# Pacing a batch's sixteen row scatters by TensorE's products instead of issuing them in one run

**Trace summary.** How to read it: one execution, slowest core, us unless ns; L and a number is a source line. 1 busy time by engine, 2 the same in 40 slices (tenths; PEclk the granted TensorE clock), 3 DMA queues, 4 the chain that set the end, 5 groups by cost and what they waited for, 6 DMA issues and landing times.

```text
span 4484.1 us, 58111 instructions
## 1 busy us (share of the span) xinstructions
PE 3496.0 (78%) x20568; PEld 1606.0 (36%) x20569; DVE 2518.4 (56%) x5570; ACT 2099.1 (47%) x4547; POOL 892.6 (20%) x686
## 2 busy tenths in 40 slices
PE   3998989657779777797777987777378969788895
PEld 1343434223333333333333333332123424244574
DVE  3665657544357434664345652553387797885523
ACT  1665655335347454465444654356045535454121
POOL 1132322220200002100021000200343323110274
PEclk8998999879889898898888988989689989899898
DMA  4544435321431214202133021320423414113388
GB/s 139 162 146 124 132 106 173 91 76 32 115 75 28 67 41 112 71 22 68 49 104 76 17 73 52 99 63 16 130 85 96 117 39 121 39 54 99 103 203 223
DMA packets 329854, 407.63 MB, mean 91 GB/s; under 512 B 44008, under 2 KB 292264, under 8 KB 321307
## 3 DMA queue, kind: packets, MB, share of 16 engines
q1 hardware_dynamic: 277292, 346.96, 27.3%
q0 software_dynamic: 18432, 35.67, 3.4%
q10 hardware_dynamic: 33664, 19.53, 1.9%
HBM read 234.38 MB, written 158.14 MB: 88 GB/s over the span
## 4 chain that ended last, share of the span: by engine, by line
PE 50%; DVE 25%; issue 8%; DMA 5%; ACT 5%; POOL 3%; ACTq 2%; SPq 2%; another core or an unknown queue 1%; POOLq 0%; DVEq 0%
PE PSUM L767 13%; PE PSUM L730 9%; PE PSUM L745 9%; DVE M L997 7%; PE PSUM L676 6%; DVE M L1000 5%; PE PSUM L789 3%; DVE PSUM L1003 2%; PE PSUM L712 2%; ACT P L937 2%; DVE best L1339 2%; DVE XR L1342 2%; ACTq L553 1%; PE PSUM L775 1%; DMA ye_d<-P,lists 1%
## 5 line engine op out<-in xcount | busy, mean ns | idle before, releaser
L937 ACT ACTIVATE P<-PSUM 128x512 f32<-128x512 f32 (+2 forms) x3520 | 1573.9, 503 | 905.3 <-PE PSUM L745 547.2
L997 DVE TENSOR_REDUCE M<-PSUM 128x1 f32<-128x768 f32 (+4 forms) x1006 | 1010.2, 1046 | 810.4 <-PE PSUM L730 794.0
L730 PE MATMUL PSUM<-KS,QS 99*128 99x512 bf16 (+3 forms) x3596 | 950.4, 350 | 452.5 <-issue 222.9
L745 PE MATMUL PSUM<-QS,KS 101*128 101x512 bf16 (+2 forms) x3520 | 1084.6, 346 | 108.7 <-ACT P L937 67.7
L767 PE MATMUL PSUM<-P,VA 128*17 128x512 f32 (+3 forms) x7040 | 782.9, 521 | 2.7 <-ACT P L937 2.1
L1000 DVE TENSOR_REDUCE M<-PSUM 128x1 f32<-128x640 f32 (+6 forms) x704 | 585.0, 831 | 200.0 <-PE PSUM L730 184.1
L745 PEld LDWEIGHTS PSUM<-QS,KS 101*128 101x128 bf16 x3520 | 332.4, 99 | 883.7 <-ACT P L937 481.5
L730 PEld LDWEIGHTS PSUM<-KS,QS 99*128 99x128 bf16 x3596 | 295.6, 100 | 925.9 <-issue 342.0
L642 POOL TENSOR_TENSOR QF<-QF,PH 128x1024 f32<-128x1024 f32 (+2 forms) x98 | 160.3, 1635 | 2118.4 <-ACT PH L892 2078.7
L1003 DVE CUSTOM_DVE_ANT_0 PSUM<-PSUM,mask 128x128 f32<-128x128 f32 x1024 | 284.9, 301 | 203.0 <-PE PSUM L730 179.4
L676 PE MATMUL PSUM<-XT,W 128*128 128x512 f32 (+2 forms) x656 | 315.1, 608 | 9.9 <-ACT P L937 5.1
(11 more groups left out here) (191 smaller groups left out, 3319.6 us busy)
## 6 DMA issues: line engine op xcount, KB each, us to landing
qk_d<-PH SPq DMA_DIRECT2D x156, 256.0 KB
xg_d<-GX SPq DMA_DIRECT2D x19, 1152.0 KB, 10.7
yg_d<-GX SPq DMA_DIRECT2D x17, 1152.0 KB
XF<-xg_d SPq DMA_DIRECT2D x18, 1024.0 KB
VA<-n_L_ffn_expert_gate_up_w SPq DMA_DIRECT2D x64, 256.0 KB, 5.7
QS<-qk_d SPq DMA_DIRECT2D x42, 384.0 KB, 5.1
KS<-qk_d SPq DMA_DIRECT2D x42, 384.0 KB, 4.9
QS<-qk_d SPq DMA_DIRECT2D x42, 256.0 KB, 5.6
```

Of the source, the lines that this page charges most:

```text
L730: mm = e.matmul(slot_heads(s, hb)[:, x, a:b], QS[0:KA, g, h + x, 128 * qt:128 * qt + 128], KS[0:KA, g, h + x, a:b], start=True, stop=True)
L745: mm = e.matmul(s[:, 0:q1 - q0], KS[0:KB, g, j, 128 * kt:128 * kt + 128], QS[0:KB, g, j, q0:q1], start=True, stop=not diag, skip_group_che ...
L937: e.activation(P[:, m % NP, 0:q1 - q0], s[:, 0:q1 - q0], ACT.Exp, scale=ly.scale).then_inc(S["act_p"], 1)
L997: e.tensor_reduce(m[:, 0, qt, h:h + hb], v[:, :, 0:kn], AX.X, ALU.max).then_inc(S["dve_a"], 1)
```

**Timings so far.**

- time, median of 3: 4491.0 us (4486.61 to 4496.15)
- profiled execution's span: 4484.1 us
- TensorE busy: 3496.0 us (78%)
- VectorE busy: 2518.4 us (56%)
- ScalarE busy: 2099.1 us (47%)
- GpSimd busy: 892.6 us (20%)
- scatters to xg_d (L1383): 64, median 976 ns each
- first scatter of batch 0, 1, 2, 3: at 411.5, 607.5, 800.5, 915.3 us

**Task.**

```python
x = x + L0_attn(layernorm(x))   # causal attention with ALiBi, w_attn, w_proj
x = x + L0_ffn(layernorm(x))    # 4 experts, each token goes to its top 2; an expert
                                # is an attention over the tokens routed to it
x = x + L1_attn(layernorm(x))   # causal attention with RoPE
x = x + L1_ffn(layernorm(x))    # 64 experts, top 8, and a shared expert
```

```python
probs = softmax(x @ router_w + router_b)
_, top2 = top_k(probs, 2)
for e in range(4):
    member = (top2 == e).any(-1)
    order = argsort(~member, stable=True)
    xg = take_along_axis(x, order, axis=1)     # routed rows first: the scattered rows
    ...
```

**Patch.** In the list of layer one's attention the sixteen scatters of batches 0, 1 and 2 get places behind "pv" tasks of the fourth head group of the next batch, and GpSimd waits for that product before it issues the scatter. Of the twelve products (0 to 11) scatters 0 to 3 wait for product 0, and scatters 4 to 15 for products 1, 1, 2, 3, 4, 4, 5, 6, 7, 7, 8, 9. Batch 3 stays as it was.

```diff
+def scatter_pace(layer):
+
+    groups = [(qc, kt) for qc in range(layer.nch) for kt in layer.key_tiles(qc)]
+    return [groups[max(0, 3 * k // 4 - 2)] for k in range(2 * NT)]
...
         else:
-            ev += [(t(2.9) + 0.02 * k, ("pl", b, k)) for k in range(16)]
+            if b == B - 1:
+                ev += [(t(2.9) + 0.02 * k, ("pl", b, k)) for k in range(16)]
...
     if not l1:
+        when = {task: t for t, task in ev}
+        ev += [(when["pv", b + 1, 3, *x] + 0.001 * (k + 1), ("pl", b, k))
+               for b in range(B - 1) for k, x in enumerate(scatter_pace(layer))]
...
                     k = task[2]
                     w.wait_ge("xg_zero", "zx", B * E0 + 2)
                     w.wait_ge("dve_x", "rc", i, 38)
+                    if i < B - 1:
+                        w.wait_ge("pe_v", "pv", i + 1, 3, *scatter_pace(O.layer)[k])
                     e.indirect_dma_start(
```

**Effect.** The edit saved 0.65% of the run time.

| | before | after |
|---|---|---|
| time, median of 4 | 4490.72 us (4486.61 to 4496.15) | 4463.57 us (4452.04 to 4469.9) |
| ratio, 95% interval | 1 | 0.9935 (0.9918 to 0.9953) |
| profiled execution's span | 4484.1 us | 4462.1 us |
| mean granted clock of TensorE | 0.892 | 0.894 |
| TensorE busy | 3496.0 us | 3497.0 us |

The kernel is 27.2 us faster, with the same work on every engine. A line number of after is 10 higher than before's (L730 is L740), and 12 higher from the scatter on (L1383 is L1395). In the other runs a line can be 1 or 2 higher than in the kernel that they were made from.

The account below looks back on a forecast made before the run. TensorE was taken to set the pace in layer one's attention. Scatter stretches lost 30 us of its work plus 8 us for the lower clock; of these 38 us, 33 would return, giving 4458 us, range 4440 to 4483.

Parts of the forecast that it names:

- The stretches of the scatters are where TensorE loses time: Layer one's attention: in three 20.5 us stretches with sixteen scatters each, TensorE is busy only 8.80, 9.29 and 10.04 us.
- VectorE stands still for 14.92 us: In the scatter stretches VectorE stands still, once for 14.92 us then 5.00 us, for something the trace can't name.
- The bytes alone don't explain it: DMA share of the three scatter stretches is 0.77, 0.55 and 0.45, yet the second loses as much as the first.
- Each batch loses about 12.7 us, 38 us in all: Scatter stretches of batches 0 to 2: 10.5, 10.0 and 9.3 us of TensorE's work missing, plus 8 us for lower clock.
- After the first four, one or two scatters go at a time: After four behind one product, a batch's other scatters go one or two at a time over most of a head group.
- Gathers of layer two in pairs let VectorE through, so short runs do no harm: Layer two's indirect gathers go in pairs, GpSimd waiting only 0.47 us for VectorE between; short runs don't freeze VectorE there.
- 33 of the 38 us come back, and a late scatter costs 0 elsewhere: Layer one's attention: 33 of 38 us return; the later last scatter costs 0 at the next batch's residual load.
- The other side that the forecast named: Each scatter freezes engines 1 us anywhere; late residual load stalls projection 5 us in three batches: 4506 us; slower, chance 0.06.

**Why the prediction was right, and where it missed.**

The change made the kernel 27.2 us faster, 4490.72 to 4463.57 us (ratio 0.9935, 0.9918 to 0.9953). The forecast was 4458 us with a range of 4440 to 4483 us.

The main cause is that sixteen scatters issued by GpSimd without a break make VectorE and ScalarE start late on what TensorE has finished, and TensorE, which works only a few buffers ahead, then stands still. Breaking the run removes most of that. Four runs show it. With all sixteen of a batch put back into one run, but 18.6 us later than in the old kernel, the time was 4488.68 us against 4489.67 us before, and the late starts had moved with the run. With the scatters at their old place in pairs, each behind the landing of the last, TensorE was busy 37.69 of 41 us beside them. With the same scatters at a quarter of their bytes nothing changed (4490.28 us). In runs of at most four, with no wait for TensorE, the gain was there too (4456.41 us). What inside the chip makes the signals late isn't shown, and neither is whether it is the issuing without a break or the number of scatters in flight, as every break also gave earlier ones time to land.

Point by point:

- *The stretches of the scatters are where TensorE loses time.* Right. Before the change it was busy 8.80 to 10.04 of 20.5 us there, and 18.64, 18.64 and 16.28 us in the same stretches of the changed kernel.
- *VectorE stands still for 14.92 us.* Over-read. The product that it waited for ended at 614.73 us and it started at 621.97 us: 7.2 us were late, the rest was ordinary waiting.
- *The bytes alone don't explain it.* Right: with a quarter of the bytes the time was 4490.28 us.
- *Each batch loses about 12.7 us, 38 us in all.* Too small. Without the 48 scatters of batches 0 to 2 the kernel takes 4438.11 us, so they cost 51.6 us. By how far ScalarE's exponentials fall behind those of that kernel the three batches cost 16.2, 20.5 and 13.7 us. The sum counted only stretches of 20.5 us and left out what came behind them: the run of batch 1 ends at 627.8 us, and from there to 640 us TensorE was granted 0.69 of full speed and busy only 8.00 of 12.2 us. After the change the three stretches have a clock of 1.00, 1.00 and 0.92.
- *After the first four, one or two scatters go at a time.* Wrong in batches 0 and 1. GpSimd also has two splits in that head group, 5.5 us each (a split breaks queries or keys of later head groups up into bf16 parts), and behind them the products that the scatters wait for had been done already, so the scatters went in runs of 4, 3, 7, 1 and 1. From 451 to 463 us, in and behind the run of seven, TensorE was busy 7.79 of 12 us. In batch 2 seven went in a row as well.
- *Gathers of layer two in pairs let VectorE through, so short runs do no harm.* The conclusion held for pairs, which cost nothing. Four in a row cost up to 4.3 us in a batch at the old place, and seven in a row 3 to 5 us each time. The row of a gather at 3168 us was no evidence for it: between 3150 and 3180 us ScalarE has no instruction that could have started late, and the first eight gathers there go in fours.
- *33 of the 38 us come back, and a late scatter costs 0 elsewhere.* This is the step that failed in size: 27 us came back out of 51.6, and 25.5 us stayed where 5 were expected. That 33 and 27 lie close is in part luck: the loss was taken 13.6 us too small and the rest 20.5 us too small, and the two errors work against each other. The late scatter's cost at the residual load was small, as forecast: the addition behind that load is 12.7 us behind where ScalarE is 11.2 us behind already. The cost came in two other ways. The runs of seven still cost 5.0, 4.3 and 3 us in the three batches, as late starts. And scatters ahead of a split on GpSimd delay the split, with it the store and the load of the next keys, and SyncE issues the row of maxima (the small transfers QS<-MR, without which TensorE can't begin the second pass of a head group) only behind that load.

The last point is a chain that can be read off. These are SyncE's rows of the changed kernel for batch 0, from the store of the second split on, and ScalarE's row that makes the maxima ready:

```profile
451.89 2.78 SPq L1447 DMA_DIRECT2D qk_d<-PH  x3
462.30 1.24 SPq L1463 DMA_DIRECT2D KS<-qk_d  x3
463.58 1.29 SPq L563 DMA_DIRECT2D QS<-MR  x2
```

```profile
456.71 1.01 ACT L929 ACTIVATE MR<-PSUM 8x1024 bf16<-8x1024 f32 x1 [2.79 <-remote]
```

and the same four of the kernel without the 48 scatters:

```profile
443.11 2.01 SPq L1436 DMA_DIRECT2D qk_d<-PH  x3
450.26 1.24 SPq L1452 DMA_DIRECT2D KS<-qk_d  x3
454.72 1.29 SPq L554 DMA_DIRECT2D QS<-MR  x2
```

```profile
453.68 1.01 ACT L920 ACTIVATE MR<-PSUM 8x1024 bf16<-8x1024 f32 x1
```

The row of maxima goes out 463.58 - 454.72 = 8.9 us later. Of these 3.0 us are ScalarE's, which has the row ready at 457.72 instead of 454.69 us, behind a late start in the run of seven; for the other 5.9 us the row is ready and waits for SyncE, which stands before the load of the keys. Without the scatters it goes out at once. In the changed kernel TensorE's timeline has

```profile
468.02 0.61 PE L755 MATMUL PSUM<-QS,KS 101*128 101x512 bf16 x1 [4.22 <-DMA QS<-MR]
```

Two things lengthen the chain. The first split starts at 434.60 instead of 428.55 us, behind the run of four. And from a split's store to the load that waits for it pass 9.9 and 10.4 us (first and second split) instead of 7.2 both times, with scatters in flight beside them. The Trainium skill, "DMA: Bandwidth & Descriptors", section "SWDGE vs HWDGE vs iDMA", says that GpSimd's software queue and the hardware queues feed different internal queues of each DMA engine, which takes turns between them; the trace agrees in direction, with these 2.7 and 3.2 us. Over layer one's attention TensorE waits 9.8 us for rows of maxima in the changed kernel, 2.2 us without the 48 scatters, and 46.1 us with the scatters in pairs, where batch 0 holds GpSimd from 413 to 457 us: that wait ate what the pairs had saved (4487.19 us).

With the run of seven broken in the changed kernel's batches 0 and 1 as well, the late starts went there and the wait for the rows rose to 17.3 us; the time was 4456.89 us, ratio 0.9923 (0.9906 to 0.9939), not told apart from the change. In the changed kernel batches 0 and 1 lose 5.0 and 4.3 us in the run of seven and 5.9 and 7.1 us at the row behind it; with the run broken they lose nothing in it and 9.5 and 9.2 us at the row. So what stays is for the most part this chain: taking the run of seven away only lets TensorE arrive earlier at the same wait. An order that keeps every split on time and every run short was not tried.

The other side that the forecast named, each scatter freezing the engines for its own microsecond wherever it runs, didn't come: the nine scatters that batch 2 of the changed kernel issues one or two at a time cost nothing (25.3 us behind the kernel without the 48 scatters among them and behind them), and neither did that batch's sixteen in pairs at the old place (48.2 us behind at the first and 47.7 us at the last).

**What to carry to other kernels.**

- Don't issue sixteen indirect scatters in one run from GpSimd beside a tight loop between TensorE, ScalarE and VectorE. Here that cost 13.7 us a batch where no other cost was in play; seven in a row cost 3 us there, and runs of four or two nothing. A wait for the landing of the last ones breaks a run as well as a wait for a product, and a wait for a product that is done already doesn't break it.
- Before spreading work over an engine's queue, list what stands behind it there and who needs that. Two splits on GpSimd led to SyncE's queue, and from there to TensorE.
- When waits have no explanation in the profile, look for what another engine issues through all of them, and compare the start with the end of the product that was awaited, not with the start of the idle time.

**What the runs showed of the hardware.**

Of the 768 exponentials of layer one's attention, 12 started 1 us or more after both their product and ScalarE's instruction before them had ended, in the kernel before, and all twelve lie within or just behind the three runs of sixteen scatters. There were 11 with a quarter of the bytes, 7 with the run put back at a later place, 2 in the changed kernel (1.6 us each, in and just behind the runs of seven), and none with pairs, with runs of four or without the scatters.

The loss grows with the length of the run: sixteen in a row at the old place cost 16.3, 18.7 and 13.7 us in batches 0, 1 and 2, seven in a row in the changed kernel 5.0, 4.3 and 3 us, and pairs nothing. The place has a part as well: in batch 0 the first four in a row cost some 2.5 us at the old place, and nothing in the changed kernel, where they go out from 429.5 us on. A scatter takes GpSimd 0.98 us whether it moves 1 KB or 256 B a row.

GpSimd's 0.98 us for a scatter says little of when it has landed. With each pair waiting for the landing of the one ahead, GpSimd stood idle for 2.2 to 6.1 us between them. The Trainium skill, "Perfetto Trace Analysis", section "DMA Instruction — SWDGE (GPSIMD)", has it that the profiler ends such an instruction when the last descriptor has been made, not when the data has moved; the trace agrees, by these waits.
